# The experts' weights split during the attention, rows written whole, and a second pass that lags

## What was changed

- The experts' weights are split into halves during the attention: one load of two chunks per group, on GpSimd a copy and a subtraction per chunk behind the last mask of a group, and a store of both halves to DRAM. `mix` loads the finished halves, 1 MB per block of tokens. ACT and GpSimd split nothing in `mix` any more.
- In `mix` a partition holds four neighbouring tokens instead of tokens 128 apart. x1 and the normalised row stand side by side in one tile, and one store writes both. ACT normalises; PE's order within a block changes.
- In `experts` the biases are loaded by ACT's queue; VectorE waits for them one operation later. There are 12 list buffers (8 before), 8 row buffers (6 before), and four buffers of `y`. In the second pass `z` follows `y` by two tiles.

```diff
+        raw = sb("w_raw", [P, PER_GROUP, WCH], F32)
+        high = sb("w_high", [P, PER_GROUP, WCH], F32R)
+        low = sb("w_low", [P, PER_GROUP, WCH], F32R)
...
+            def load_weights(w):
+                for i in range(PER_GROUP):
+                    chunk = PER_GROUP * w + i
+                    if chunk < HALF:
+                        sp.dma_start(raw[:, i, :], w1_v[chunk, :, :]).then_inc(raw_in, 16)
+                    else:
+                        sp.dma_start(raw[:, i, :].rearrange("p (o c) -> p o c", c=C), w2_v[chunk - HALF, :, :, :]
+                                     ).then_inc(raw_in, 16)
+
+            def store_weights(w):
+                sp.wait_ge(w_low_made, PER_GROUP * (w + 1))
+                here = slice(PER_GROUP * w, PER_GROUP * (w + 1))
+                sp.dma_start(split_dram[0][:, here, :], high[:, :, :].bitcast(F32)).then_inc(split_out, 16)
+                sp.dma_start(split_dram[1][:, here, :], low[:, :, :].bitcast(F32)).then_inc(split_out, 16)
+
             sp.wait_ge(ones_made, 2)
             for g in range(BUFS):
                 load(g)
+            load_weights(0)
...
-                elif e[0] == "sum" and (e[1] + 1) % NSTEP == 0 and (e[1] + 1) // NSTEP + BUFS - 1 < NG:
-
+                elif e[0] == "sum" and (e[1] + 1) % NSTEP == 0:
+                    w = e[1] // NSTEP
                     sp.wait_ge(summed, e[1] + 1)
-                    load((e[1] + 1) // NSTEP + BUFS - 1)
+                    if w + BUFS < NG:
+                        load(w + BUFS)
+                    store_weights(w)
+                    if w + 1 < NG:
+                        load_weights(w + 1)
+            sp.wait_ge(split_out, 2 * 16 * NG)
...
+                if c == CH - 1 and r == TILES - 1:
+                    w = s // NSTEP
+                    pool.wait_ge(raw_in, 16 * PER_GROUP * (w + 1))
+                    if w:
+                        pool.wait_ge(split_out, 2 * 16 * w)
+                    for i in range(PER_GROUP):
+                        nc.gpsimd.tensor_copy(high[:, i, :], raw[:, i, :]).then_inc(w_high_made, 1)
+                        pool.wait_ge(w_high_made, PER_GROUP * w + i + 1)
+                        nc.gpsimd.tensor_tensor(out=low[:, i, :], in0=raw[:, i, :], in1=high[:, i, :].bitcast(F32),
+                                                op=ALU.subtract).then_inc(w_low_made, 1)
...
-        x_v = x.rearrange("b (c j p) d -> (b c) p j d", p=P, j=TILES)
-        y_v = y_dram.rearrange("(n j p) d -> n p j d", p=P, j=TILES)
-        rows_v = rows_dram[0:B * T, :].rearrange("(n j p) (h d) -> n p j h d", p=P, j=TILES, h=2)
+        x_v = x.rearrange("b (c p j) d -> (b c) p j d", p=P, j=TILES)
+        y_v = y_dram.rearrange("(n p j) d -> n p j d", p=P, j=TILES)
+        rows_v = rows_dram[0:B * T, :].rearrange("(n p j) d -> n p j d", p=P, j=TILES)
...
+            def load_chunks(k):
+                chunks = slice(k // 2 * WLOADS, (k // 2 + 1) * WLOADS)
+                sp.dma_start(w_sb[k % 2][:, chunks, :].bitcast(F32), split_dram[k % 2][:, chunks, :]
+                             ).then_inc(experts_in, 16)
...
             for n in range(NB):
+                if n + YB < NB:
+                    sp.wait_ge(rows_turned, units(n, False) + 2)
+                    load_y(n + YB)
                 if n + XB < NB:
-                    sp.wait_ge(rows_turned, units(n, False) + 2)
-                    load_y(n + XB)
-                sp.wait_ge(x1_made, 2 * n + 2)
-                sp.dma_start(rows_v[n, :, :, 1, :], x_in[:, n % XB, :, :]).then_inc(x1_stored[n % XB], 16)
-                for c in range(RAWS + 2 * n, min(RAWS + 2 * n + 2, CHUNKS)):
-                    load_chunk(c)
+                    sp.wait_ge(x1_made, 2 * n + 2)
+                    load_x(n + XB)
+                load_chunks(n)
                 sp.wait_ge(xn_made, n + 1)
-                sp.dma_start(rows_v[n, :, :, 0, :], xn[:, n % 2, :, :]).then_inc(xn_stored[n % 2], 16)
-                if n + XB < NB:
-                    sp.wait_ge(x1_stored[n % XB], 16 * (n // XB + 1))
-                    load_x(n + XB)
-            for u in range(XB):
-                sp.wait_ge(x1_stored[u], 16 * len(range(u, NB, XB)))
+                sp.dma_start(rows_v[n, :, :, :], rowt[:, n % 2, :, :]).then_inc(rows_stored[n % 2], 16)
             for u in range(2):
-                sp.wait_ge(xn_stored[u], 16 * (NB // 2))
+                sp.wait_ge(rows_stored[u], 16 * (NB // 2))
+            sp.wait_ge(experts_in, 16 * NB)
...
-            def split(c):
-                pool.wait_ge(w_hi_made, c + 1)
-                nc.gpsimd.tensor_tensor(out=w_lo[:, c, :], in0=raw[:, c % RAWS, :], in1=w_hi[:, c, :].bitcast(F32),
-                                        op=ALU.subtract).then_inc(w_lo_made, 1)
...
-            for c in range(RAWS):
-                split(c)
             pool.wait_ge(prefilled, 3 * 16)
             for n in range(NB + 2):
                 if n >= 2:
                     scatter(n - 2)
-                for c in range(RAWS + 2 * n, min(RAWS + 2 * n + 2, CHUNKS)):
-                    split(c)
             pool.wait_ge(scattered, 16 * TOP * NT)
...
-            def split(c):
-                act.wait_ge(raw_in[c % RAWS], 16 * (c // RAWS + 1))
-                nc.scalar.copy(w_hi[:, c, :], raw[:, c % RAWS, :]).then_inc(w_hi_made, 1)
+            def normalise(n):
+                act.wait_ge(scale_made, n + 1)
+                for j in range(TILES):
+                    last = nc.scalar.activation(rowt[:, n % 2, j, 0:C], rowt[:, n % 2, j, C:2 * C], ACT.Identity,
+                                                scale=rstd[:, n % 2, j:j + 1], bias=shift[:, n % 2, j:j + 1])
+                last.then_inc(xn_made, 1)
...
                 if 1 <= n <= NB:
-                    copy_turned(xt)
+                    normalise(n - 1)
                 if n >= 2:
                     act.wait_ge(away_made, n - 1)
                     nc.scalar.activation(ratio[:, :], away[:, :], ACT.Exp).then_inc(ratio_made, 1)
                 if 1 <= n <= NB:
-                    act.wait_ge(routed, n)
-                    act.wait_ge(logits_turned, n - 1) if n > 1 else None
-                    nc.scalar.activation(by_expert[:, :], ps_r[0:E, :], ACT.Identity,
-                                         bias=br_sb[:, 0:1]).then_inc(by_expert_made, 1)
+                    copy_turned(xt)
                 if n + 2 < NB:
                     act.wait_ge(mixed, 2 * n + 4)
                     copy_turned(yt)
-                for c in range(RAWS + 2 * n, min(RAWS + 2 * n + 2, CHUNKS)):
-                    split(c)
+                if 1 <= n <= NB:
+                    act.wait_ge(routed, n)
+                    if n > 1:
+                        act.wait_ge(logits_turned, n - 1)
+                    nc.scalar.activation(by_expert[:, :], ps_r[0:E, :], ACT.Identity,
+                                         bias=br_sb[:, 0:1]).then_inc(by_expert_made, 1)
             act.wait_ge(prefilled, 3 * 16)
...
                         dve.wait_ge(mixed, 2 * n + i + 1)
-                        part = x_in[:, u, 2 * i:2 * i + 2, :].rearrange("p j d -> p (j d)")
-                        tt(out=part, in0=ps_x[i][:, :], in1=part, op=ALU.add).then_inc(x1_made, 1)
+                        tt(out=rowt[:, n % 2, 2 * i:2 * i + 2, C:2 * C],
+                           in0=ps_x[i][:, :].rearrange("p (j d) -> p j d", j=2),
+                           in1=x_in[:, n % XB, 2 * i:2 * i + 2, :], op=ALU.add).then_inc(x1_made, 1)
...
-                    for j in range(TILES):
-                        last = ts(xn[:, n % 2, j, :], x_in[:, u, j, :], mv[:, j, 0:1], rstd[:, j:j + 1],
-                                  ALU.subtract, ALU.mult)
-                    last.then_inc(xn_made, 1)
+                    stt(out=shift[:, n % 2, :], in0=mv[:, :, 0], scalar=-1.0, in1=rstd[:, n % 2, :],
+                        op0=ALU.mult, op1=ALU.mult).then_inc(scale_made, 1)
+                if normal:
+                    dve.wait_ge(scale_made, n + 1)
...
             for n in range(NB + 2):
-                if 1 <= n <= NB:
-                    pe.wait_ge(xn_made, n)
-                    turn(xn[:, (n - 1) % 2, :, :])
                 if n + 1 < NB:
                     mix_heads(n + 1)
                 if 1 <= n <= NB:
-                    route(n - 1)
+                    pe.wait_ge(xn_made, n)
+                    turn(rowt[:, (n - 1) % 2, :, 0:C])
                 if n >= 2:
                     count(n - 2)
                 if n + 2 < NB:
                     turn_y(n + 2)
                 if 1 <= n <= NB:
+                    route(n - 1)
                     turn_logits(n - 1)
...
-LISTS = 8
-ROWBUFS = 6
+LISTS = 12
+ROWBUFS = 8
 ZBUFS = 4
+YBUFS = 4
+LAG = 2
...
-            for bias, to, width in ((b1, b1_sb, F), (b2, b2_sb, C)):
-                sp.dma_start(to[:, :, :].rearrange("p e n -> p (e n)"),
```

(136 more changed lines are left out.)

7 lines of the change are left out of this document (removed).

## The program it belongs to

```python
x = x + attention(_layernorm(x)) @ Wc          # causal, 16 heads of 16
xf = _layernorm(x)
logits = xf @ Wr + br
topk_w, topk_idx = jax.lax.top_k(logits, 2)
topk_w = jax.nn.softmax(topk_w, axis=-1)
gate = jnp.sum(jax.nn.one_hot(topk_idx, 8) * topk_w[..., None], axis=1)
h = jax.nn.relu(jnp.einsum('th,ehf->etf', xf, W1) + b1[:, None, :])
y = jnp.einsum('etf,efh->eth', h, W2) + b2[:, None, :]
x = x + jnp.einsum('te,eth->th', gate, y)
```

## Baseline

| what | value |
|---|---|
| time, median of 3 runs | 2800.82 us (2800.75 to 2811.23) |
| the profiled execution's own time | 2823.18 us |
| its span | 2821.4 us |
| mean granted TensorE clock | 0.912 of full speed |
| PE, VectorE (DVE), ACT, GpSimd (POOL) busy | 86%, 75%, 52%, 27% of the span |
| highest rate of the DMA engines in one of 40 slices | 281 GB/s |
| stages in the trace | `mix` about 2028 to 2268 us, `experts` from there |

### One profiled run, no edit

The page is one execution under the profiler, slowest core; times in us unless marked ns, Lnnn a source line. Parts: engine busy times, 40 slices in busy tenths (PEclk is TensorE's granted clock), DMA queues, the critical chain, the costliest instruction groups (busy, mean ns, idle before and its releaser), DMA issues. The chain is left out here.

```text
span 2821.4 us, 49091 instructions
## 1 busy us (share of the span) xinstructions
PE 2424.3 (86%) x15842; PEld 1365.5 (48%) x15842; DVE 2124.5 (75%) x5168; ACT 1469.6 (52%) x2478; POOL 765.8 (27%) x1056
## 2 busy tenths in 40 slices
PE   6885389999998999999999999998787349999998
PEld 6664133333343333333333333332264139988997
DVE  3886589888988989888889888870098627776776
ACT  2443047777776766766777777676533112222222
POOL 1444011111011011011011111101158735556554
PEclk8987579999999999999999999996799669999999
DMA  3665922243144044034044224000297223333332
GB/s 140 232 237 188 124 40 27 39 61 46 22 61 59 11 58 61 14 53 60 10 58 60 32 35 61 7 7 6 80 281 207 76 96 113 109 112 93 110 112 82
DMA packets 170132, 231.21 MB, mean 82 GB/s; under 512 B 71715, under 2 KB 127397, under 8 KB 163248
## 3 DMA queue, kind: packets, MB, share of 16 engines
q1 hardware_dynamic: 145920, 169.45, 29.3%
q0 software_dynamic: 22640, 56.39, 6.6%
q10 hardware_dynamic: 1344, 2.45, 0.2%
HBM read 140.12 MB, written 89.93 MB: 82 GB/s over the span
## 5 line engine op out<-in xcount | busy, mean ns | idle before, releaser
L763 ACT ACTIVATE prob<-ps_s 128x512 f32<-128x512 f32 (+5 forms) x1620 | 1078.7, 714 | 541.0 <-PE ps_s L857 538.1
L784 DVE TENSOR_REDUCE maxes<-ps_m 128x2 f32<-128x1024 f32 x768 | 913.5, 1221 | 118.6 <-PE ps_m L892 116.0
L892 PE MATMUL ps_m<-k_st,q_st 48*128 48x512 f32 (+3 forms) x2560 | 608.2, 446 | 115.9 <-DMA v_sb<-v_dram 56.2
L857 PE MATMUL ps_s<-q_st,k_st 50*128 50x512 f32 (+3 forms) x2560 | 618.5, 419 | 76.3 <-ACT prob L763 56.0
L875 PE MATMUL ps_o<-prob,v_sb 128*17 128x512 f32 (+3 forms) x5120 | 630.8, 566 | 1.4 <-ACT prob L763 0.7
L741 POOL TENSOR_SCALAR_AFFINE_SELECT prob<-prob 128x256 f32<-128x256 f32 x512 | 203.2, 406 | 1501.5 <-ACT prob L763 1370.9
L892 PEld LDWEIGHTS ps_m<-k_st,q_st 48*128 48x128 f32 x2560 | 276.5, 193 | 576.9 <-DVE maxes L784 267.1
L788 DVE CUSTOM_DVE_ANT_0 junk<-ps_m,causal 128x128 f32<-128x128 f32 (+3 forms) x1024 | 453.0, 484 | 76.3 <-PE ps_m L892 75.0
L857 PEld LDWEIGHTS ps_s<-q_st,k_st 50*128 50x128 f32 x2560 | 322.5, 193 | 313.4 <-ACT prob L763 235.7
L1650 ACT ACTIVATE h_hi<-ps_turned 128x512 fp32r<-128x512 f32 x142 | 85.1, 599 | 236.9 <-PE ps_turned L1749 235.4
L875 PEld LDWEIGHTS ps_o<-prob,v_sb 128*17 128x17 f32 x5120 | 87.3, 96 | 177.6 <-issue 148.6
(11 more groups left out here) (182 smaller groups left out, 3085.3 us busy)
## 6 DMA issues: line engine op xcount, KB each, us to landing
parts_dram<-parts SPq DMA_DIRECT2D x64, 512.0 KB, 3.4
q_st<-parts_dram SPq DMA_DIRECT2D x96, 256.0 KB, 15.4
k_st<-parts_dram SPq DMA_DIRECT2D x96, 256.0 KB, 17.2
v_dram<-v_out SPq DMA_DIRECT2D x16, 544.0 KB, 5.3
v_sb<-v_dram SPq DMA_DIRECT2D x16, 544.0 KB, 25.4
xin<-in_L_attn_x SPq DMA_DIRECT2D x16, 512.0 KB, 5.6
y_dram<-y_sb SPq DMA_DIRECT2D x64, 128.0 KB, 2.0
y_in<-y_dram SPq DMA_DIRECT2D x16, 512.0 KB, 7.3
```

Source lines behind the costliest of these rows:

```text
L763: last_exp = nc.scalar.activation(prob[:, at:at + n, lo:TB], bank[:, 0:n, lo:TB], ACT.Exp, scale=DH ** -0.5)
L784: return nc.vector.tensor_reduce(maxes[:, 2 * pair:2 * pair + 2, qt, kc], bank[:, :, :], AX.X, ALU.max)
L857: mm = nc.tensor.matmul(ps_s[k % 2][:, i, lo:TB], k_st[half(h % 2, ROWS), w % BUFS, h // 2, kt * P:(kt + 1) * P], q_st[half(h % 2, ROWS), ...
L892: mm = nc.tensor.matmul(ps_m[slot][:, i, 0:wide], q_st[half(i, STACK), w % BUFS, pair, qt * P:(qt + 1) * P], k_st[half(i, STACK), w % BUFS ...
```

## Timing with the edit

Run time went up by 1.6%.

The changed kernel takes 2855.73 us (median of 10 runs, 2842.10 to 2892.82), the kernel before 2810.00 us in the same comparison (10 runs, 2800.75 to 2833.47). The ratio is 1.0164, with a 95% interval of 1.0124 to 1.0205. The forecast was 2765 us and faster. An execution over 1.5% above the fastest of its kernel, as the one of 2892.82 us here, is left out of a ratio.

What follows compares the result with a forecast made beforehand. GpSimd, with its indirect writes and low halves, was taken to end the stage before `experts`. The terms -30 - 11 + 1 + 5 = -35 us gave 2765 us, range 2742 to 2798.

Steps and rivals of the forecast that it cites:

- the price of moving the split into the attention: Attention: GpSimd idles 1501.5 us before its masks; storing the last group's halves, with small delays, costs 5 us.
- The strongest way to a slower kernel: Attention: GpSimd's operations hold up VectorE, or transfers the rows of maxima; 80 us lost against 41 won, 2840 us; slower 0.08.
- The argument for that half: Attention: VectorE's PSUM read beside GpSimd's subtraction took 0.16 us, undisturbed, and the maxima read PSUM too.
- The list writes: `mix`: 24 of 32 low halves behind GpSimd's first indirect write are taken out, 24 x 1.255 = 30 us saved.
- VectorE would not become the new end: `mix`: VectorE loses the normalisation and waits such as 2.41 us for a product, so it should not end the stage.
- The biases: Start of `experts`: biases issued from ACT's queue at the start and waited for one operation later save about 11 us.
- the lag of the second pass: `experts`, second pass: the lag is worth 0 to 4 us and costs about 3 at the end; +1 in the sum.

## Afterwards

### Why the prediction was wrong

The main cause of the outcome: in the attention, the split's stores and loads (1.5 MB per group of heads) are issued on SyncE's queue directly ahead of the small store of y, whose buffer VectorE needs again in the next group. VectorE's wait for that store grew from 8.6 to 51.2 us in sum, TensorE stood with it, and its clock fell. In the profiled executions the attention ended 77.5 us later, and the 33.8 us that the later stages gained could not pay for it. The numbers that show it: with four y buffers instead of two, and all else as changed but one buffer of partial sums, the kernel took 2786.0 us beside 2818.2 of the kernel before; with the same transfers issued earlier in the group, 2784.4; with the transfers kept and GpSimd's operations taken out, 2867.8.

- **The step that failed** is the price of moving the split into the attention. The prediction said that GpSimd has idle time there and that the transfers cost one store at the stage's end, 5 us with small delays. It measured 77.5 us. The idle engine was rightly read; the wait behind the queue was put at nothing. The trace of the kernel before had the warning: VectorE already waited for the store of y in 7 of the groups, 8.6 us in sum and as little as 0.2 us in one. That wait had no slack left. At one group the store was issued 1.9 us later and landed 1.7 us later after its issue than before, and VectorE's wait for it grew from 0.60 to 5.65 us.
- **A wait cost more than itself.** VectorE's waits for the store grew by 42.6 us, and the attention by 77.5. TensorE was idle for 34.4 us more and busy for 44.1 us more with the same products, at a lower clock; at the dearest group a wait of 5.65 us was followed by 43.0 us for work that took 30.2 before, at a granted clock of 0.59 against 1.00. The prediction had no term for that. That the clock followed from the wait is shown by the run with four y buffers, where the mean granted clock from 402 to 1900 us is 0.98, against 0.91 in the changed kernel and 0.97 before. With the transfers issued earlier it is 0.96, and with them in place and GpSimd's operations taken out 0.91 again. How the 77.5 us divide is read from one execution of each kernel and is no finer than that.
- **The strongest way to a slower kernel** was put at 80 us lost in the attention, by GpSimd's four operations per group holding up VectorE or by their transfers delaying the rows of maxima, with a chance of 0.08. The size came out near by luck: it was 16 groups times 5 us of GpSimd's operations, and these did no harm. Without the transfers, and with the operations kept, the kernel took 2766.2 us. The transfers were the cause, but what they delayed was the store of y. The argument for that half, that VectorE's reads of PSUM pass beside GpSimd's subtraction, held: the maxima took 1222 ns against 1221, and 1229 at most in both kernels. The Trainium skill says under "Who interferes with whom" of "SBUF — State Buffer" that a VectorE instruction with at most one SBUF input, outside the modes that use both ports, does not contend with GpSimd; these traces agree.
- **The list writes gave 19.6 us, not 30, and that was the best case.** The prediction expected GpSimd's chain to be shorter by its 24 x 1.255 us of subtractions. They went, but from the second list write on GpSimd waited 11.7 us for VectorE's slots (52.7 less the first 41.0) where it had waited 1.1. VectorE itself waited 39.8 us for the row stores: a block's rows are now one store of 1 MB from one of two buffers, and the buffer is needed again two blocks later. With four y buffers in the attention, or with the transfers issued earlier, the same stretch gained only 9.8 and 9.4 us, while VectorE waited 49.7 and 45.5 us for the row stores. That VectorE would not become the new end was true for the table of experts but not for the slots. No run isolated this part.
- **The biases gave 8.05 us, not 11.** Loaded earlier and through ACT's queue, they are no longer what VectorE waits for first. But the first gather of rows now waits 9.47 us for its list, against 2.22 before, with the 3 MB of biases issued ahead of it. That the biases delay the list is not shown by a run of its own.
- **The rest of `experts` gave 6.1 us where the lag of the second pass had been put at a cost of 1.** The prediction gave no row for that term. TensorE was busy for 98.5 of the 100 us around the border of the passes, against 95.35 before, at a granted clock of 1.00 against 0.97; the three last results at the end follow each other at once. No run parts the lag from the added buffers.
- **Without the failed step the sum comes out near, by luck.** With the transfers earlier in the group the kernel is 33.8 us under the kernel before (2818.24 less 2784.44; by the interval of the ratio, 8 to 52 us), and the forecast had been 35. The terms do not bear it out: in that kernel's trace the list writes gave 9.4 us and not 30, the start of `experts` 8.8 and not 11, the rest 4.9 where 1 had been put as a cost, and the attention itself was 17.0 us shorter where 5 had been put as a cost.

### What to carry to other kernels

Before bulk transfers are put on a queue that also carries small stores, look up who waits for those stores to free a buffer, and how much slack that wait has: a wait of 0.2 to 2.4 us in the trace of before means there is none. Place the bulk elsewhere in the queue's program (here nine steps earlier in the group, with which the kernel took 2784.4 us beside 2818.2 of the kernel before), or give the small store more buffers (here 2 KB per partition, 2786.0 us). And price a pause of TensorE with the clock that follows it, not by its length alone.

### What the runs showed of the hardware

- With about 5 MB issued ahead on the same queue at a group's end, the issue of one store of 128 KB held SyncE for up to 17.1 us (median 0.39 us), and up to 28.6 us passed from a store's issue to its landing (median 2.1 us). With 1.5 MB of it issued earlier the greatest issue time fell to 0.51 us, but the greatest time to landing only to 26.3 us; in the kernel before it was 26.2. The Trainium skill says in "Queues, rings and completion order" of "DMA: Bandwidth & Descriptors" that on each DMA engine the descriptors of SyncE's row are consumed in ring order; the shorter time to landing with the transfers out of the store's way, 26.3 us and not 28.6, agrees with that.
- TensorE's clock can stay at its lower level, 1.2 GHz, while the engine works: in 43.0 us that followed a pause of 4.7 us TensorE was busy for 41.00 us at a mean granted clock of 0.59.
- GpSimd's copy of 128x512 from fp32 to fp32r took 0.61 us and its subtraction of the same size 1.28 us, and VectorE's maxima took at most 1229 ns with these operations beside some of them and without them.
